# Two experts' half-filled tiles put together in one tile of a mixture-of-experts kernel

**Profiler page.** One profiled execution on the slowest core, in us unless ns is written; L12 is line 12 of the kernel. 1 busy time (PEld: TensorE's weight loads), 2 busy tenths in 40 slices (PEclk: granted clock), 3 DMA queues, 4 the chain that ended last, 5 costly groups with the idle time before them and its releaser, 6 DMA issues.

```text
span 1054.7 us, 24300 instructions
## 1 busy us (share of the span) xinstructions
PE 1015.6 (96%) x6140; PEld 687.8 (65%) x6141; DVE 567.9 (54%) x1858; ACT 389.5 (37%) x1018; POOL 542.5 (51%) x448
## 2 busy tenths in 40 slices
PE   7999999999999879999999999999999999999997
PEld 6776776767777536566666666666666666666644
DVE  3557676576765655344554544445545454545445
ACT  2444535445354221123343333333333334333310
POOL 2000637356373557416666666666666666666620
PEclk9999999999999999999999999999999999999999
DMA  8223637366373568747667677666677777776679
GB/s 243 62 67 99 200 107 221 119 178 200 104 219 99 182 198 232 221 128 117 121 118 119 119 120 120 118 122 116 119 121 122 118 119 120 119 120 119 98 189 329
DMA packets 147457, 151.93 MB, mean 144 GB/s; under 512 B 15360, under 2 KB 139232, under 8 KB 147424
## 3 DMA queue, kind: packets, MB, share of 16 engines
q0 software_dynamic: 41472, 54.65, 31.0%
q1 hardware_dynamic: 98624, 89.95, 29.3%
q10 hardware_dynamic: 7328, 6.90, 2.5%
HBM read 75.44 MB, written 76.01 MB: 144 GB/s over the span
## 4 chain that ended last, share of the span: by engine, by line
PE 55%; DMA 1%; DVE 1%; issue 0%; SPq 0%; ACT 0%; DVEq 0%
PE banks L1764 25%; PE banks L1773 9%; PE banks L1778 6%; PE banks L1752 6%; PE banks L1790 3%; PE banks L1808 3%; PE banks L1823 2%; DMA acc_d<-ys 0%; DMA wd<-in_L_ffn_down_w 0%; DMA xp<-rows_d 0%; DVE ys L1688 0%; PE banks L1781 0%; SPq L1533 0%; DVE wgu L1706 0%; DVE wgu L1724 0%
## 5 line engine op out<-in xcount | busy, mean ns | idle before, releaser
L1605 POOL DMA_INDIRECT acc_d<-ye,token x224 | 349.2, 1559 | 223.9 <-DMA acc_d<-ye,token 98.3
L259 POOL DMA_INDIRECT rows_d<-xp,slots x192 | 186.2, 970 | 236.5 <-issue 155.1
L1764 PE MATMUL banks<-wgu,xeT 128*128 x896 | 304.3, 462 | 0.0
L1764 PEld LDWEIGHTS banks<-wgu,xeT 128*128 128x128 f32 x896 | 153.5, 191 | 48.6 <-issue 0.2
L1669 DVE COPY token<-xp 128x1 uint32<-128x1 uint32 x224 | 34.5, 154 | 261.4 <-ACT sg L1634 261.4
L1619 ACT ACTIVATE xeT<-banks 128x256 f32<-128x256 f32 x224 | 85.8, 383 | 159.3 <-PE banks L1752 154.5
L1634 ACT ACTIVATE sg<-banks 128x177 f32<-128x177 f32 x224 | 71.5, 319 | 182.7 <-PE banks L1764 182.7
L1773 PE MATMUL banks<-wd,hT 128*128 x448 | 134.1, 381 | 0.0
L948 PE MATMUL banks<-xnT,wqk 128*128 128x256 f32 x512 | 118.0, 382 | 0.0
L1674 DVE SCALAR_TENSOR_TENSOR hp<-hg,sg,banks 128x176 f32<-128x176 f32 x336 | 103.1, 335 | 8.0
L948 PEld LDWEIGHTS banks<-xnT,wqk 128*128 128x128 f32 x512 | 95.1, 190 | 16.8 <-issue 5.2
(11 more groups left out here) (208 smaller groups left out, 1155.8 us busy)
## 6 DMA issues: line engine op xcount, KB each, us to landing
xp<-rows_d SPq DMA_DIRECT2D x224, 128.5 KB
wgu<-acc_d SPq DMA_DIRECT2D x16, 512.0 KB, 8.4
wgu<-in_L_ffn_gate_w SPq DMA_DIRECT2D x16, 352.0 KB
wgu<-in_L_ffn_up_w SPq DMA_DIRECT2D x16, 352.0 KB
wd<-in_L_ffn_down_w SPq DMA_DIRECT2D x112, 48.0 KB
rows_d<-pad_row SPq DMA_DIRECT2D x8, 514.0 KB, 10.1
xt<-in_L_attn_x SPq DMA_DIRECT2D x16, 256.0 KB, 3.5
xr<-in_L_attn_x SPq DMA_DIRECT2D x16, 256.0 KB, 3.7
```

The source lines that it names most:

```text
L259: pool.indirect_dma_start(R["rows_d"][:, :], bass.IndirectOffsetOnAxis(ap=R["slots"][:, p, b * ST + t, k:k + 1], axis=0), R["xp"][p][b][:, ...
L1605: pool.indirect_dma_start(acc_d[s % 2][:, :], bass.IndirectOffsetOnAxis(ap=token[s][:], axis=0), ye[z][:], None, compute_op=ALU.add).then_ ...
L1764: ins = nc.tensor.matmul(pb[:, 2 + p, 0:WIDE], xeT[p][:, k, :], wgu[:, bass.ds(e, 1), k, :].rearrange("p o c -> p (o c)"), start=(k == 0), ...
```

**Starting point.**

- time, median of 3 runs: 1062.38 us (1060.18 to 1063.01)
- the profiled execution's own time: 1056.76 us
- its span: 1054.7 us
- TensorE (PE) busy: 1015.6 us, 96%
- VectorE (DVE) busy: 567.9 us, 54%
- GpSimd (POOL) busy: 542.5 us, 51%
- ScalarE (ACT) busy: 389.5 us, 37%
- HBM traffic: 144 GB/s over the span

**Computes.**

```python
x = x + attention(layernorm(x))              # linear attention, 4096 tokens of D = 256
xf = layernorm(x)                            # [T = 4096, 256]
scores = sigmoid(xf @ w_router)              # [T, E = 32]
topk_idx = top 6 of the corrected scores in the best 4 of 8 groups of experts
topk_w = take(scores, topk_idx)
combine = zeros(T, E).at[token, topk_idx].add(topk_w)
g = einsum('th,ehm->etm', xf, gate_w)        # gate_w, up_w [32, 256, 176]
u = einsum('th,ehm->etm', xf, up_w)
eo = einsum('etm,emh->eth', silu(g) * u, down_w)      # down_w [32, 176, 256]
routed = einsum('te,eth->th', combine, eo)
shared = (silu(xf @ sh_gate_w) * (xf @ sh_up_w)) @ sh_down_w
return x + routed + shared
```

**Patch.** The work is laid out in 208 tiles, 26 rounds of 8. In each of the first 16 rounds tile 4 is a mixed tile: its partitions 0 to 63 hold a half tile of one expert and 64 to 127 a half tile of another. Experts are counted in halves of 64 rows; an odd half at the end of an expert goes to a mixed tile, and full tiles beyond 192 spill into mixed tiles as two halves of the same expert.

For the mixed tile, gate and up and both down products are done as two matmuls of 64 output partitions each, in the two column groups of the array, each with its own weights. The second expert's weights are copied within SBUF from the resident weights to a fixed place (`other_gu`, 361 KB; `other_main`, 128 KB), and both experts' rests of 48 rows (49 KB each) to another. SyncE issues these copies ahead of the row load of tile 2 of the round, after a wait for the previous mixed tile's down product (`ye_ready[0]`). The scatter of the mixed tile is two scatters of 64 rows, one to each accumulator; the accumulators then change places for the tiles behind it and so from round to round. The load of an input of the late shared expert (`xs[0]`) moves behind the rounds, since its buffer holds the copied weights. The code that makes the table is longer, on VectorE, in the stage before the rounds.

```diff
-NTILES = (T * TOPK + E * (P - 1)) // P
 UNROLL = 8
 SLOTS = 4
-NT = -(-NTILES // UNROLL) * UNROLL
+MIXED, MIX_AT = E // 2, 4
+PLAIN = T * TOPK // P
+NT = PLAIN + MIXED
+assert NT % UNROLL == 0 and 2 * P * PLAIN + 2 * P * MIXED >= 2 * (T * TOPK + E * (HALF - 1))
+ROWS_AT, EXPERTS_AT, HALF_ROWS_AT, HALF_EXPERTS_AT = 0, NT, 2 * NT, 2 * NT + 2 * MIXED
+LISTED = 2 * NT + 4 * MIXED
+OTHERS = 6
...
+            def count_halves():
+
+                link(nc.vector.tensor_tensor(cnt[:, 0:E], next_row[:], first_row[:], ALU.subtract))
+                link(nc.vector.tensor_scalar(halves_i[:], cnt[:, 0:E], float(HALF - 1), None, ALU.add))
+                link(nc.vector.tensor_scalar(halves_i[:], halves_i[:], 6, None, ALU.logical_shift_right))
+                link(nc.vector.tensor_copy(steps[:, 1, :], halves_i[:]))
+                link(nc.vector.tensor_scalar(part_n[:], halves_i[:], 1, None, ALU.logical_shift_right))
+                link(nc.vector.tensor_copy(fulls_of[:], part_n[:]))
+                link(nc.vector.tensor_tensor_scan(ends[:, 0, :], onesE[:], fulls_of[:], 0.0, ALU.mult, ALU.add))
+                link(nc.vector.scalar_tensor_tensor(out=steps[:, 1, :], in0=fulls_of[:], scalar=-2.0,
+                                                    in1=steps[:, 1, :], op0=ALU.mult, op1=ALU.add))
+                link(nc.vector.tensor_tensor_scan(ends[:, 1, :], onesE[:], steps[:, 1, :], 0.0, ALU.mult, ALU.add))
+                link(nc.vector.scalar_tensor_tensor(out=half_at[:, 0:E], in0=fulls_of[:], scalar=-float(P),
+                                                    in1=cnt[:, 0:E], op0=ALU.mult, op1=ALU.add))
+
+                link(nc.vector.tensor_tensor(steps[:, 0, :], cnt[:, 1:E + 1], half_at[:, 0:E], ALU.subtract))
+                link(nc.vector.tensor_tensor(steps[:, 1, :], half_at[:, 1:E + 1], half_at[:, 0:E], ALU.subtract))
...
+        other_token = sb("other_token", [HALF, 2], U32, own)
+        half_loaded, half_added = sem("half_loaded"), sem("half_added")
...
+        other_gu = xs[0][:].rearrange("p k t -> p (k t)")[:, 0:KD * WIDE].rearrange("p (k c) -> p k c", k=KD)
+        other_main = xs[0][:].rearrange("p k t -> p (k t)")[:, KD * WIDE:KD * WIDE + D]
+        half_rests = late["half_rests"]
...
+                def other_expert(r, first):
+
+                    e = sp.value_load(flat[0:1, bass.ds(HALF_EXPERTS_AT + 1 + 2 * r, 1)], min_val=0, max_val=E - 1)
+                    if not first:
+                        apart(sp, ye_ready[0], use(r - 1, MIX_AT) + 1, passed)
+                    sp.dma_start(other_gu, wgu[:, bass.ds(e, 1), :, :].rearrange("p o k c -> p (o k) c"))\
+                      .then_inc(half_loaded, 16)
+                    sp.dma_start(other_main, wd[:, bass.ds(e, 1), 0, :].rearrange("p o d -> p (o d)"))\
+                      .then_inc(half_loaded, 16)
+                    first_e = sp.value_load(flat[0:1, bass.ds(HALF_EXPERTS_AT + 2 * r, 1)], min_val=0, max_val=E - 1)
+                    for dst, of in zip(half_rests, (first_e, e)):
+                        sp.dma_start(dst, wd[0:MR, bass.ds(of, 1), 1, :].rearrange("p o d -> p (o d)"))\
+                          .then_inc(half_loaded, 16)
+
+                def one_round(r, first, mixed):
                     for s in range(SLOTS if first else 0, UNROLL):
+                        z = s % SLOTS
+                        if mixed and s == (SLOTS if first else 2):
+                            other_expert(r, first)
+                        if mixed and s == MIX_AT:
+                            rows = [sp.value_load(flat[0:1, bass.ds(HALF_ROWS_AT + h + 2 * r, 1)], min_val=0,
+                                                  max_val=NROWS - P) for h in range(2)]
+                            apart(sp, h_made[s % 2], use(*off(r, s, -SLOTS)) + 1, passed)
+                            sp.dma_start(xe[z][0:HALF, :], rows_d[bass.ds(rows[0], HALF), :]).then_inc(row_loaded[z], 16)
+                            sp.dma_start(xe[z][HALF:P, :], rows_d[bass.ds(rows[1], HALF), :]).then_inc(half_loaded, 16)
+                            if not first:
+                                apart(sp, half_added, 16 * r, passed)
+                            sp.dma_start(other_token[:], rows_d[bass.ds(rows[1], HALF), D - 1:ROW].bitcast(U32))\
+                              .then_inc(half_loaded, 16)
+                            continue
                         row = sp.value_load(flat[0:1, bass.ds(UNROLL * r + s, 1)], min_val=0, max_val=NROWS - P)
...
                         apart(sp, h_made[s % 2], use(*off(r, s, -SLOTS)) + 1, passed)
                         sp.dma_start(xe[z], rows_d[bass.ds(row, P), :]).then_inc(row_loaded[z], 16)
...
+                i, s = early[-1]
+                sp.wait_ge(y_ready[s], FREE + i + 1)
+                one_round(0, True, True)
+                with sp.Fori(1, MIXED) as r:
+                    one_round(r, False, True)
+                with sp.Fori(MIXED, ROUNDS) as r:
+                    one_round(r, False, False)
+
                 i, s = blocks[-2]
-                sp.wait_ge(y_ready[s], FREE + i)
+                sp.wait_ge(ye_ready[0], use(MIXED - 1, MIX_AT) + 1)
                 sp.dma_start(xs[s][:], x2nT_d[:, :, (2 * i + s) * SP_TOK:(2 * i + s + 1) * SP_TOK])\
                   .then_inc(xs_loaded[s], 16)
-
-                one_round(0, True)
-                with sp.Fori(1, ROUNDS) as r:
-                    one_round(r, False)
                 for z in range(SLOTS):
                     sp.wait_ge(added[z], 16 * (NT // SLOTS))
+                sp.wait_ge(half_added, 16 * MIXED)
...
-                def one_round(r, first):
+                def one_round(r, first, mixed, turned=0):
                     for s in range(UNROLL):
 
                         z = s % SLOTS
-                        if not (first and s < 2):
-                            apart(pool, added[(s - 2) % SLOTS], 16 * held(*off(r, s, -2)) + 16, passed)
+                        acc = acc_d[(s + turned + (mixed and s > MIX_AT)) % 2]
+                        if mixed and s == MIX_AT + 2:
+                            apart(pool, half_added, 16 * r + 16, passed)
+                        elif not (first and s < 2):
+                            back = 1 if mixed and s == MIX_AT + 1 else 2
+                            apart(pool, added[(s - back) % SLOTS], 16 * held(*off(r, s, -back)) + 16, passed)
                         apart(pool, ye_made[s % 2], use(r, s) + 1, passed)
+                        if mixed and s == MIX_AT:
+                            pool.indirect_dma_start(
+                                acc[:, :], bass.IndirectOffsetOnAxis(ap=token[s][0:HALF], axis=0),
+                                ye[z][0:HALF], None, compute_op=ALU.add).then_inc(added[z], 16)
+                            apart(pool, added[(s - 1) % SLOTS], 16 * held(r, s - 1) + 16, passed)
+                            apart(pool, half_loaded, 16 * OTHERS * (r + 1), passed)
+                            pool.indirect_dma_start(
+                                acc_d[(s + turned + 1) % 2][:, :],
+                                bass.IndirectOffsetOnAxis(ap=other_token[:, 1:2], axis=0),
+                                ye[z][HALF:P], None, compute_op=ALU.add).then_inc(half_added, 16)
+                            continue
                         pool.indirect_dma_start(
-                            acc_d[s % 2][:, :],
+                            acc[:, :],
                             bass.IndirectOffsetOnAxis(ap=token[s][:], axis=0),
                             ye[z][:], None, compute_op=ALU.add).then_inc(added[z], 16)
 
-                one_round(0, True)
-                with pool.Fori(1, ROUNDS) as r:
-                    one_round(r, False)
+                one_round(0, True, True)
+                with pool.Fori(1, MIXED - 1, 2) as r:
+                    one_round(r, False, True, 1)
+                    one_round(r + 1, False, True, 0)
+                one_round(MIXED - 1, False, True, 1)
+                with pool.Fori(MIXED, ROUNDS) as r:
+                    one_round(r, False, False)
...
+                    if mixed and s == (MIX_AT + SLOTS) % UNROLL:
+                        dve.wait_ge(half_added, 16 * r)
                     nc.vector.tensor_copy(ye[z][:], pb[:, 6 + s % 2, 0:D]).then_inc(ye_made[s % 2], 1)
...
+                        if mixed and s == MIX_AT:
+                            dve.wait_ge(half_loaded, 16 * OTHERS * (r + 1))
...
+                    if mixed:
+                        pe.wait_ge(half_loaded, 16 * OTHERS * (r + 1))
...
+                def gate_up(r, s, e, mixed=False):
                     p = s % 2
                     pe.wait_ge(xeT_made[p], use(r, s) + 1)
                     pe.wait_ge(h_made[p], use(r, s))
+                    if mixed:
+                        for k in range(KD):
+                            nc.tensor.matmul(pb[0:HALF, 2 + p, 0:WIDE], xeT[p][:, k, 0:HALF],
```

(125 more changed lines are left out.)

87 lines of the change are left out of this document (41 added, 46 removed).

**Outcome.** New time over old: 1.0859, so slower.

The changed kernel took 1152.77 us (median of 4 runs, 1151.2 to 1154.11), the kernel before beside it 1061.41 us (1060.18 to 1063.01): a ratio of 1.0859, 95% interval 1.0837 to 1.0882. It is slower by 91 us, although it works through 16 tiles fewer. The profiled spans are 1151.1 us and 1054.7 us, 96.4 us apart.

A forecast was written before the change was run, and what follows sets the result against it. The prediction took TensorE, busy for all 50.00 us of a window, to bound the expert rounds. It summed -38 + 52 + 16 x 0.2 to about +15 us, hence 1076 us, range 1044 to 1092 us.

The forecast's parts named there:

- The direction: Whole kernel: slower by over 0.3%, chance 0.65, against 0.27 for faster and 0.08 for within 0.3%.
- Two rounds fewer give 38 us: Expert rounds: 16 of 224 tiles go, two rounds of 19.2 us, 38 us less, all on the path.
- SyncE's queue, not TensorE, sets the mixed round: Before row tile 2's load: SyncE waits, then issues four copies with two table reads; tile there 6.3 us after the wait.
- The stall, taken as 3.5 us: TensorE at row tile 2: would stand about 4 us, 3.5 with some overlap; 52 us for 15 rounds.
- 0.2 us for the mixed tile on TensorE: Mixed tile's doubled matmuls: column groups run together, so 0.2 us allowed for each of 16 mixed rounds.
- The scatter chain, hidden in the stall: Scatters to the same accumulator: an extra half scatter stretches a round by some 1 us, hidden in the stall.
- The way to a faster kernel: SyncE's five DMAs back to back, rows in 2 us: stall at most 1 us, near 1041 us; faster had chance 0.27.

**Why the prediction was wrong.**

The direction held, and so did the stall behind SyncE's queue; what such a stall does to TensorE's clock was missing, and with other terms too low the size was far off: 1076 us was forecast, at most 1092, and 1152.77 us was measured. The main cause of the loss is the stall of TensorE in each of 15 rounds, 4.4 us, while SyncE issues four weight copies ahead of a row load, with the lower clock that follows it, 2.4 us: about 100 us together, against 38 us that the two saved rounds give.

**Two rounds fewer give 38 us.** Right. A plain round takes 19.2 us as before, and there are 26 rounds in all, not 28.

**SyncE's queue, not TensorE, sets the mixed round.** Right. SyncE waits for the down product of the last mixed tile, then issues four weight copies, and only then the load of row tile 2, which TensorE needs first. The row load is issued 4.8 us after the wait ends, the rows land 2.15 us later, and TensorE stands idle for 4.1 to 4.3 us in each of 15 rounds. With the four copies gone and the wait left in place, the kernel took 1089.62 us and not 1152.77: 63 us hang on the issue of the copies and on what follows from it (not the whole 100 us, as a new stall of 1.3 to 2.6 us then came at the mixed tile). With copies of about 6 KB in place of 590 KB it took 1156.19 us, so it is the instructions on SyncE and not the bytes. With the copies issued further back, where the wait was long fulfilled, it took 1158.16 us, so it is not the wait. The Trainium skill (DMA: Bandwidth & Descriptors, section "Issuing engines are not separate DMA queues") says that issuing from several engines saves only the sequencer's time for the issue, "which is usually small relative to the DMA itself". Here it was not small where it mattered: 0.52 to 0.59 us for each copy, and 4.8 us up to the row load, against 2.15 us for the row load to land.

**The stall, taken as 3.5 us.** Mis-sized. The prediction's own steps gave 4 us, from 3.3 us of issue and 3.0 us of landing; I then took off half a us for an overlap that no row showed. Measured were 4.8 and 2.15 us, errors that partly cancel, and a stall of 4.4 us on average, counted from when the tile would otherwise have begun. That is 0.9 us in each of 15 rounds, 13 us.

**What was left out: the clock.** This is the step that failed. The prediction priced a stall at its own length. But behind each stall the granted clock was down from 1.00 to 0.50, the level of 1.2 GHz. In 12 of the 15 rounds TensorE worked at it for 5.2 us, in which it did what takes 2.68 us at the full clock; in the first three it was part of that time. That is 2.4 us in a round on average, 36 us in 15 rounds, more than any other error. Without the copies the stalls within the rounds were mostly 1.3 to 1.9 us, and the windows from 500 to 800 us have a clock of 1.00, with the same column groups; with the groups gone and the stall kept, the clock still fell (0.86 from 650 to 700 us); with the copies moved, the lower clock moved to the new place of the stall. So the fall hangs on the long stall. The Trainium skill (TensorE: Matmul & The Clock Gate, section "HAM oscillation — how this bites in real kernels") tells of a loop whose wait for each slice of data makes every following tile start cold, so that the price is paid in every turn. The trace agrees: from the fourth of the 15 rounds on 5.2 us at the lower level behind each stall, and a mean clock of 0.86 from 600 to 800 us.

**0.2 us for the mixed tile on TensorE.** Mis-sized. The column groups do run together: each pair of gate-and-up matmuls starts within 0.01 us, and the four pairs follow each other in the 0.30 us that one full matmul takes. What costs is around them: 0.29, 0.24 and 0.64 us in three slots, 1.2 us in all. The 0.64 is at the rest product, where the mixed tile's groups no longer run beside the next tile's rest. In 15 rounds that is 18 us, 15 more than the 3 us that I allowed. Only 9 us came back when the mixed tile was multiplied over the whole array (1143.52 us), as the idle time grew from 4.2 to 4.9 us.

**The scatter chain, hidden in the stall.** Right within the changed kernel's mixed rounds, in which GpSimd's scatters of full tiles wait 127 us for results and 6 us for a landed scatter from 500 to 850 us. Without copies and with plain loads its lag appears as one stall of 7.0 us at the end of the mixed rounds; in the changed kernel that stall, behind the last half scatter as well, is 3.3 us.

**Round 0 and the ends.** Left out: 3.7 us before the rounds, and about 11 us for round 0 and the end of the mixed rounds.

The prediction's terms, 38 us saved and 52 and 3 us added, make 17 us and not the 15 that it gives. With these, 17 + 13 + 36 + 15 + 15 is 96 us, against 96.4 between the profiled spans and 91 between the medians.

**The way to a faster kernel**, 1041 us with SyncE's DMAs back to back and the rows there in 2 us, was half true: the rows did land in 2.15 us, but two copies in a row were issued 0.7 us apart, and each of the two table reads with its checks stood for about another 0.9 us. Even without the copies and with one plain load of 128 rows for the mixed tile, which asks less of SyncE than that case, the kernel took 1071.73 us beside 1061.32 for the kernel before, some 30 us above 1041.

**What to carry to other kernels.**

Before giving work to an engine that is hardly busy, write down its instructions between the event that releases it and the next thing that the bound engine needs: here five DMA issues and two table reads stood between, and neither the size of the copies nor their place in the queue changed the time by more than 0.5%. Price a stall of TensorE with what the granted clock does behind it, from rows of the same kernel, and not at its own length alone. And a saving of whole rounds is quickly eaten by a small charge on each remaining one: 38 us over 16 rounds leaves 2.4 us each, and the mixed tile's own matmuls took half of that.

**What the runs showed of the hardware.**

- A copy within SBUF on SyncE takes 0.52 to 0.59 us to issue, where a row load from DRAM takes 0.34. Cut down to one partition, the first copy took 0.76 us (0.56 with 128 partitions), the second 0.58 (0.52) and the two small ones 0.52 each (0.58): in sum not less. The two loads of 64 rows each for the mixed tile took 0.53 and 0.51 us, more than the load of 128 rows.
- A read of the table on SyncE right behind the issue of a copy took 0.54 to 0.71 us in the changed kernel, all 13 times from 500 to 850 us; the reads ahead of the row loads took 0.27 us in the median.
- Stalls of 4.1 to 4.3 us were followed by a clock of 0.50; in the kernel without copies the rounds with stalls of 1.3 to 1.9 us, and one of 2.55 us, kept 1.00. The one wait of 3.3 us at the end of the mixed rounds was followed by gate-and-up matmuls of 2.56 us as well, in the changed kernel and in the one without copies. The time at the lower level behind stalls of one length was not the same each time: the slot behind took 4.2 to 5.2 us.
- A scatter of 64 rows occupies GpSimd for 1.43 us, one of 128 rows for 1.56: halving a scatter hardly shortens its issue.
